# Routing weights of the second mixture: broadcast by transfers from DRAM instead of by a selection product on TensorE

## The diff under test

The routing phase turns `comb` in float32 (32 x 2048) and stores it to a DRAM tensor. The expert phase has no selection product and no selection matrix: for each routed expert the SyncE queue loads its row of 512 weights from DRAM to all 128 partitions, into one of four buffers, and VectorE's second multiply reads that buffer in SBUF instead of `CB` in PSUM. The load of an expert's row stands in SyncE's order behind the load of its matrices and waits until the multiply that used the buffer is done. The counts of `full_done` are shifted by the new initial value; what they wait for is the same.

```diff
@@ group_route_phase
-        parts = ph.sb("parts", [P, NT, 3, E32], BF16)
+        combT = ph.sb("combT", [E32, N])
-        T = ph.ps("T", [3 * E32, 2, 2 * S], BF16)
+        T = ph.ps("T", [E32, 4, S])
+            @block.sync
+            def _(sp):
+                for q in range(NT // TPB):
+                    sp.wait_ge(taken, q + 1)
+                    sp.dma_start(k.comb[:, q * S:(q + 1) * S], combT[:, q * S:(q + 1) * S]).then_inc(stored, 16)
+                sp.wait_ge(stored, 16 * (NT // TPB))
...
-                        mm = nc.tensor.transpose(T[:, q % 2, i * P:(i + 1) * P], parts[:, t].rearrange("p a e -> p (a e)"),
-                                                 k.identb[:])
+                        mm = nc.tensor.transpose(T[:, q, i * P:(i + 1) * P], comb[:, q * TPB + i, :], k.identf[:])
...
-                    nc.scalar.copy(r.combT[:, q * S:(q + 1) * S], T[:, q % 2, 0:S]).then_inc(taken, 1)
+                    nc.scalar.copy(combT[:, q * S:(q + 1) * S], T[:, q, :]).then_inc(taken, 1)
...
-                step.after(v.tensor_scalar(comb[:], comb[:], SCALE1, None, ALU.mult))
-                step.after(v.tensor_copy(parts[:, :, 0, :], comb[:]))
-                step.after(v.tensor_tensor(comb[:], comb[:], parts[:, :, 0, :], ALU.subtract))
-                step.after(v.tensor_copy(parts[:, :, 1, :], comb[:]))
-                v.tensor_tensor(parts[:, :, 2, :], comb[:], parts[:, :, 1, :], ALU.subtract).then_inc(parts_ready, 1)
+                v.tensor_scalar(comb[:], comb[:], SCALE1, None, ALU.mult).then_inc(comb_ready, 1)
@@ gated_experts_phase
-        picks = ph.sb("picks", [3 * E32, E32, P])
-        pick = ph.sb("pick", [3 * E32, E32, P], BF16)
+        NCB = 4
+        comb = ph.sb("comb", [P, NCB, S])
-        CB = ph.ps("CB", [P, 2, S])
...
-                sp.dma_start(picks[:], io["c_pick"]).then_inc(p_loaded, 16)
                 with sp.Fori(0, NC) as c:
                     for e in range(NE):
                         sp.wait_ge(w_split, c * NE + slot_before(e) + NW + 1)
                         sp.dma_start(raw[:, e % NW], io["w_gated"][e]).then_inc(w_loaded[e % NW], 16)
-                sp.wait_ge(p_loaded, 16)
+                        if e < E32:
+                            sp.wait_ge(full_done, c * NE + e + (1 + SHARED if e >= NCB else 1))
+                            sp.dma_start(comb[:, e % NCB, :], k.comb[e:e + 1, bass.ds(c * S, S)].to_broadcast([P, S])
+                                         ).then_inc(comb_loaded[e % NCB], 16)
...
                     for w, ps in ((wg, G), (wu, U)):
                         for kd in range(KD):
-                            product(nc, ps[:, e % 2, :], w[:, kd, :], k.xnT[:, kd, bass.ds(c * S, S)], kd == 0, kd == KD - 1)
-                    mm = nc.tensor.matmul(CB[:, e % 2, :], pick[:, e % E32, :], r.combT[:, bass.ds(c * S, S)],
-                                          start=True, stop=True)
+                            mm = product(nc, ps[:, e % 2, :], w[:, kd, :], k.xnT[:, kd, bass.ds(c * S, S)], kd == 0, kd == KD - 1)
                     mm.then_inc(gu_ready, 1)
...
-                pe.wait_ge(p_ready, 1)
...
-                        nc.vector.tensor_tensor(full[:, i, :], prod[:, i, :], CB[:, i, :], ALU.mult).then_inc(full_done, 1)
+                        dve.wait_ge(comb_loaded[e % NCB], c * (16 * (E32 // NCB)) + (e // NCB) * 16 + 16)
+                        nc.vector.tensor_tensor(full[:, i, :], prod[:, i, :], comb[:, e % NCB, :], ALU.mult).then_inc(full_done, 1)
...
-                dve.wait_ge(p_loaded, 16)
-                nc.vector.tensor_copy(pick[:], picks[:]).then_inc(p_ready, 1)
```

More of the change, by code:

```diff
@@ L1924, in group_route_phase @@
         sums = ph.sb("sums", [P, NT])
-        parts = ph.sb("parts", [P, NT, 3, E32], BF16)
+        combT = ph.sb("combT", [E32, N])
         L = ph.ps("L", [P, NT, E32])
-        T = ph.ps("T", [3 * E32, 2, 2 * S], BF16)
-        l_ready, sig_done, dve_step, parts_ready, turned, taken = (
-            ph.sem(n) for n in ("l_ready", "sig_done", "dve_step", "parts_ready", "turned", "taken"))
+        T = ph.ps("T", [E32, 4, S])
+        l_ready, sig_done, dve_step, comb_ready, turned, taken, stored = (
+            ph.sem(n) for n in ("l_ready", "sig_done", "dve_step", "comb_ready", "turned", "taken", "stored"))
         with nc.Block() as block:
+            @block.sync
[4 more added lines that the diff above has]
+                sp.wait_ge(stored, 16 * (NT // TPB))
             @block.tensor
@@ L1934, in _ @@
                 turn_logits(nc, k, w.logitsT, L, E32).then_inc(l_ready, 1)
-                pe.wait_ge(parts_ready, 1)
+                pe.wait_ge(comb_ready, 1)
                 for q in range(NT // TPB):
-                    if q >= 2:
-                        pe.wait_ge(taken, q - 1)
                     for i in range(TPB):
-                        t = q * TPB + i
-                        mm = nc.tensor.transpose(T[:, q % 2, i * P:(i + 1) * P], parts[:, t].rearrange("p a e -> p (a e)"),
-                                                 k.identb[:])
+                        mm = nc.tensor.transpose(T[:, q, i * P:(i + 1) * P], comb[:, q * TPB + i, :], k.identf[:])
                     mm.then_inc(turned, 1)
@@ L2035, in gated_experts_phase @@
         hid = Pair.of(ph, "hid", [P, NHID, S])
-        picks = ph.sb("picks", [3 * E32, E32, P])
-        pick = ph.sb("pick", [3 * E32, E32, P], BF16)
+        NCB = 4
+        comb = ph.sb("comb", [P, NCB, S])
         G, U = ph.ps("G", [P, 2, S]), ph.ps("U", [P, 2, S])
-        CB = ph.ps("CB", [P, 2, S])
         Y = ph.ps("Y", [P, 2, 2, D])
-        p_loaded, p_ready = ph.sem("p_loaded"), ph.sem("p_ready")
+        comb_loaded = [ph.sem(f"comb_loaded{i}") for i in range(NCB)]
         w_loaded = [ph.sem(f"w_loaded{i}") for i in range(NW)]
@@ L2071, in up @@
                     pe.wait_ge(w_split, c * NE + e + NW + 1)
-                    pe.wait_ge(full_done, c * NE + e + 1)
+                    pe.wait_ge(full_done, c * NE + e + NCB + SHARED - 1)
                     for w, ps in ((wg, G), (wu, U)):
                         for kd in range(KD):
-                            product(nc, ps[:, e % 2, :], w[:, kd, :], k.xnT[:, kd, bass.ds(c * S, S)], kd == 0, kd == KD - 1)
-                    mm = nc.tensor.matmul(CB[:, e % 2, :], pick[:, e % E32, :], r.combT[:, bass.ds(c * S, S)],
-                                          start=True, stop=True)
+                            mm = product(nc, ps[:, e % 2, :], w[:, kd, :], k.xnT[:, kd, bass.ds(c * S, S)], kd == 0, kd == KD - 1)
                     mm.then_inc(gu_ready, 1)
@@ L2108, in hidden_high @@
                 def hidden_high(c, e):
-                    act.wait_ge(full_done, c * NE + e + 3)
+                    act.wait_ge(full_done, c * NE + e + NCB + SHARED + 1)
                     act.wait_ge(down_done, c * NE + slot_before(e, NHID) + NW + 1)
@@ L2147, in hidden_low @@
                     low_part(nc.vector, hid[:, e % NHID, :], full[:, e % 2, :]).then_inc(hid_done, 1)
-                dve.sem_inc(full_done, 2)
+                dve.sem_inc(full_done, NCB + SHARED)
                 dve.sem_inc(prod_done, 2)
@@ L2168, in gated_moe @@
         r = Routes()
-        r.combT = ph.sb("combT", [3 * E32, N], BF16)
         w = Weights(ph)
@@ L2238, in program @@
         k.xg = nc.dram_tensor("xg", (8 * 640, D), F32, kind="Internal").ap()
+        k.comb = nc.dram_tensor("comb", (E32, N), F32, kind="Internal").ap()
         k.yg = nc.dram_tensor("yg", (8 * 640, D), F32, kind="Internal").ap()
@@ L2313, in constants @@
     c["c_iota"] = np.broadcast_to(np.arange(32, dtype=np.float32), (P, 32)).copy()
-    c["c_pick"] = np.ascontiguousarray(np.broadcast_to((np.arange(3 * E32)[:, None] % E32 == np.arange(E32)[None, :])[:, :, None],
-                                                       (3 * E32, E32, P))).astype(np.float32)
     inv_freq = (1.0 / np.float32(10000.0) ** (np.arange(0, DH, 2, dtype=np.float32) / np.float32(DH))).astype(np.float32)
```

## The program it belongs to

```python
def _L1_ffn_ref(hidden_states, gate_w, gate_bias, w_gate, w_up, w_down, sh_gate, sh_up, sh_down):
    E, H, I, G, TKG, TOPK, NSH, SCALE = 32, 256, 128, 8, 4, 8, 2, 2.5
    h = hidden_states.reshape(-1, Hd)
    scores = jax.nn.sigmoid(h.astype(jnp.float32) @ gate_w.T)
    ...
    tkw = jnp.take_along_axis(scores, tki, axis=1)
    tkw = tkw / (tkw.sum(-1, keepdims=True) + 1e-20)
    tkw = tkw * SCALE
    combine = (jax.nn.one_hot(tki, E, dtype=tkw.dtype) * tkw[..., None]).sum(1)
    g = jax.nn.silu(jnp.einsum('th,eih->tei', h, w_gate))
    u = jnp.einsum('th,eih->tei', h, w_up)
    routed = jnp.einsum('tei,ehi->th', g * u * combine[:, :, None], w_down)
    sg = jax.nn.silu(h @ sh_gate.T)
    shared = sg * (h @ sh_up.T) @ sh_down.T
    return (routed + shared).reshape(B, S, Hd)
```

## Where the time went without the edit

| | |
|---|---|
| time, median of 3 runs | 2828.33 us (2825.16 to 2829.62) |
| profiled execution: its time, and the span of the profile | 2839.09 us, 2837.3 us |
| granted TensorE clock over the span | 0.872 of full speed |
| whole span, busy: TensorE, VectorE, ScalarE, GpSimd | 79%, 63%, 42%, 30% |
| expert loop of the second mixture | about 1062 to 1678 us of the span |
| in it, from 1370 to 1525 us: TensorE, VectorE, ScalarE, GpSimd busy | 151.29, 109.21, 70.72, 64.57 us |
| same stretch: granted clock, share of the DMA engines, GB/s | 1.00, 0.27, 86 |

### Profiler output for the unedited kernel

The page is one execution under the profiler, slowest core; times in us unless marked ns, Lnnn a source line. Parts: engine busy times, 40 slices in busy tenths (PEclk is TensorE's granted clock), DMA queues, the critical chain, the costliest instruction groups (busy, mean ns, idle before and its releaser), DMA issues. The chain is left out here.

```text
span 2837.3 us, 40279 instructions
## 1 busy us (share of the span) xinstructions
PE 2235.4 (79%) x13814; PEld 1657.7 (58%) x13818; DVE 1777.8 (63%) x3598; ACT 1191.4 (42%) x1685; POOL 844.0 (30%) x689
## 2 busy tenths in 40 slices
PE   6898729976998729999999978999826928709992
PEld 4433429975433428888888865333425927609992
DVE  4697439876797466767676773676344746716663
ACT  3476316642376324444444434565413503314440
POOL 4111233334111214434344434000243244151114
PEclk7799759987899759999999988999767969859996
DMA  4432027734421012222222225221015321043213
GB/s 141 141 100 68 17 98 245 229 101 124 115 70 47 10 50 90 79 94 89 84 90 86 89 87 168 63 58 37 6 48 176 129 70 50 23 153 132 96 53 98
DMA packets 168979, 262.76 MB, mean 93 GB/s; under 512 B 22752, under 2 KB 103033, under 8 KB 168752
## 3 DMA queue, kind: packets, MB, share of 16 engines
q1 hardware_dynamic: 161168, 242.59, 27.2%
q0 software_dynamic: 7680, 18.52, 2.2%
HBM read 206.49 MB, written 55.05 MB: 92 GB/s over the span
## 5 line engine op out<-in xcount | busy, mean ns | idle before, releaser
L814 ACT ACTIVATE att_probs<-att_ST 128x1024 f32<-128x1024 f32 x384 | 378.3, 1023 | 210.4 <-PE att_ST L675 104.9
L76 POOL TENSOR_TENSOR experts_W_low<-experts_raw,experts_W_high 128x768 fp32r<-128x768 f32 x136 | 251.3, 1849 | 417.6 <-ACT experts_W_high L2106 417.6
L775 DVE TENSOR_REDUCE att_M<-att_SA 128x1 f32<-128x512 f32 x512 | 318.7, 683 | 81.2 <-PE att_SA L660 79.3
L76 DVE TENSOR_TENSOR experts_hid_low<-experts_full,experts_hid_high 128x512 fp32r<-128x512 f32 x136 | 244.8, 1800 | 105.5 <-ACT experts_hid_high L2111 105.5
L660 PE MATMUL att_SA<-att_Ks,att_Qs 48*128 48x512 f32 x768 | 280.2, 517 | 20.1 <-DMA att_Qs<-qparts 8.1
L76 POOL TENSOR_TENSOR matrices_W_low<-matrices_raw,matrices_W_high 128x2048 fp32r<-128x2048 f32 x29 | 133.8, 4615 | 368.3 <-ACT matrices_W_high L1764 368.3
L81 PE MATMUL experts_Y<-matrices_W_high,experts_hT_high 128*128 128x256 f32 x768 | 227.1, 296 | 1.5 <-DVE experts_hT_low L76 1.5
L675 PE MATMUL att_ST<-att_Qs,att_Ks 50*128 50x512 f32 x768 | 189.9, 470 | 46.3 <-DMA att_Qs<-att_mT 22.3
L660 PEld LDWEIGHTS att_SA<-att_Ks,att_Qs 48*128 48x128 f32 x768 | 113.9, 195 | 185.8 <-DVE att_M L775 111.6
L712 PE MATMUL att_O<-att_probs,att_Vg 128*32 128x512 f32 x1536 | 215.7, 635 | 1.6 <-ACT att_probs L814 1.6
L83 PE MATMUL experts_Y<-matrices_W_high,experts_hT_low 128*128 128x256 f32 x768 | 214.6, 279 | 0.0
(11 more groups left out here) (374 smaller groups left out, 6040.5 us busy)
## 6 DMA issues: line engine op xcount, KB each, us to landing
experts_raw<-in_w_gated SPq DMA_DIRECT2D x136, 384.0 KB, 3.0
matrices_raw<-in_L_ffn_w SPq DMA_DIRECT2D x32, 1024.0 KB, 7.0
matrices_raw<-in_L_ffn_W SPq DMA_DIRECT2D x16, 1024.0 KB, 7.0
kparts<-att_probs SPq DMA_DIRECT2D x48, 256.0 KB
qparts<-att_probs SPq DMA_DIRECT2D x48, 256.0 KB
att_Ks<-kparts SPq DMA_DIRECT2D x96, 128.0 KB, 2.9
att_Qs<-qparts SPq DMA_DIRECT2D x96, 128.0 KB, 3.2
matrices_raw<-in_L_ffn_c_fc SPq DMA_DIRECT2D x8, 1024.0 KB, 6.2
```

The costliest lines, as they stand in the source:

```text
L76: return vector.tensor_tensor(pair.low, full, pair.high.bitcast(F32), ALU.subtract)
L775: ins = nc.vector.tensor_reduce(M[:, G % 2, c:c + 1], SA[:, at % RING, :], AX.X, ALU.max)
L814: nc.scalar.activation(probs[:, kt % 2, j2], ST[:, j2], ACT.Exp).then_inc(exp_done, 1)
```

## Timing with the edit

The kernel now needs 0.51% less time.

| | before | changed |
|---|---|---|
| time, median of 5 runs | 2828.33 us (2825.16 to 2833.04) | 2815.98 us (2810.39 to 2817.30) |
| ratio, 95% interval | | 0.9949 (0.9932 to 0.9965) |
| profiled execution: its time, span | 2839.09, 2837.3 us | 2815.98, 2814.2 us |
| first transpose of the logits to the first product of the experts | 1008.6 to 1061.9: 53.3 us | 1003.0 to 1050.2: 47.2 us |
| first product of the experts to the last add of `Y` | 1061.9 to 1677.7: 615.8 us | 1050.2 to 1654.2: 604.0 us |

The kernel became faster by 0.5%, 12 us by the medians; 38 us were forecast. Behind the last add the two profiles take the same time (1159.6 and 1160.0 us). Ahead of the stage they are 5.6 us apart (1008.6 and 1003.0 us), where the change touches nothing: the profiled execution of the kernel before was itself 11 us above that kernel's median.

A forecast was written before the change was run, and what follows sets the result against it. TensorE, working without gaps in the four loop passes over the 34 gated experts, was taken as the bound. 2828.3 - 31 (selection product) - 7 (start of the stage) = 2790 us, between 2778 and 2811.

The forecast's parts named there:

- the removed product: Expert loop, TensorE: without the selection product each expert takes 0.23 us less, times 136: 31 us, all on the path.
- the start of the stage: Before the experts' first product: selection matrix gone and four VectorE steps fewer, less the stores and their wait; net 7 us gained.
- The step that failed: Expert loop, VectorE: the second multiply, reading SBUF instead of PSUM, was taken at the same 0.69 us.
- 0.48 us of slack an expert: Expert loop: VectorE waits 0.48 us each for the activation, more than 0.23 us, so TensorE stays the bound.
- the subtraction's 1.8 us and its cause: Expert loop: VectorE's low-part subtraction takes 1.8 us because it overlaps GpSimd's, but is timed by TensorE.
- The transfers were hidden: Expert loop: broadcasts of 256 KB per expert beside 384 KB of weights, issued about four experts ahead, queues a quarter busy: hidden.
- the rival that I had named as the strongest: Expert loop: 128 reads of one 2 KB DRAM row make loads need 4.6 us an expert; about 2855 us; slower 0.04.
- the weights without the selection matrix ahead of them: Start of the stage: weights first in the queue, TensorE held 8 us instead of 15.2; 7 us gained.
- four VectorE steps: Routing: four VectorE steps of some 0.7 us each leave.
- the stores: Start of the stage: the stores and their wait give about 3 us back.

## Afterwards

### Why the prediction was right in direction and wrong in size

The forecast was 2790 us (2778 to 2811) from 2828.3: 31 us for the removed product and 7 at the start of the stage. Measured were 2816 us, above that range.

**The main cause.** The expert loop gained 11.8 us where 31 were forecast, because a ring of three engines (ScalarE, GpSimd, VectorE) now sets its pace. The changed kernel's second multiply reads both inputs from SBUF, and when GpSimd's subtraction of the matrices starts ahead of it, it ends only 0.55 us after GpSimd: 2.3 us instead of 0.69. Behind it stand, in ScalarE's fixed order, the high part of the hidden values, the next silu and the next matrices' conversion, which releases GpSimd's next subtraction, which again starts 0.06 us ahead of the next multiply. Once round is 4.34 us (0.04 + 0.52 + 0.49 + 0.90 + 1.84 + 0.55), while TensorE alone needs 4.18. With the multiply reading ones in PSUM and every transfer kept the kernel took 2792 us, and the multiply took 0.69 us although GpSimd again started 0.06 us ahead of it; with only the order of the factors changed, so that the PSUM factor comes last, 2791 us.

**The price of the removed matmul was right.** I had read 0.23 us an expert from the starts of the matmuls on TensorE. With the selection product alone taken out of the kernel before, an expert took 4.18 us instead of 4.41 and the kernel 2801 us, 29 less than the 2830 us of the kernel before on the same chip. Its stage gained 27.8 us of the 31: at three pass starts its mean granted clock was 0.79 for 8 us, and each time it took 1.8 us longer from one pass start to the next than in the kernel that reads ones in PSUM, whose clock was 1.00 there.

**The step that failed** was one clause: the second multiply "reads SBUF instead of PSUM; I take it at the same 0.69 us". It was 2.3 us. With it fell the step that VectorE has 0.48 us of slack an expert and so follows TensorE: the slack had been counted with the old duration. The loss is 0.155 us (4.335 less 4.180) in each of 136 experts, 21 us, and the three kernels that kept every transfer and brought the multiply back to 0.69 us (0.72 in the mean of one) took 21 to 25 us less than the changed kernel.

The profile of before held a warning. VectorE's low-part subtraction, also with both inputs in SBUF, took 1.93 us beside GpSimd and 0.69 where GpSimd was idle, while the multiplies with one input in PSUM took 0.69 throughout. I had quoted the subtraction's 1.8 us and its cause, and used it for the operation that had the property and not for the one to which the change gave it. But the warning was a partial one, as the old timeline shows:

```profile
1402.21 1.85 POOL L76 TENSOR_TENSOR experts_W_low<-experts_raw,experts_W_high 128x768 fp32r<-128x768 f32 x1 [2.56 <-ACT experts_W_high L2106]
...
1402.68 1.93 DVE L76 TENSOR_TENSOR experts_hid_low<-experts_full,experts_hid_high 128x512 fp32r<-128x512 f32 x1 [0.78 <-ACT experts_hid_high L2111]
...
1405.62 0.69 DVE L2143 TENSOR_TENSOR experts_full<-experts_prod,experts_CB 128x512 f32<-128x512 f32 x1
...
1406.62 1.85 POOL L76 TENSOR_TENSOR experts_W_low<-experts_raw,experts_W_high 128x768 fp32r<-128x768 f32 x1 [2.56 <-ACT experts_W_high L2106]
```

The second multiply, from 1405.62 to 1406.31, fell between two subtractions of GpSimd. In the old trace the two overlap only at the first two experts of each pass, in 8 of 128 multiplies. It is from there that the changed kernel's ring starts, and it then keeps the two together to the end of the pass.

The Trainium skill, "SBUF — State Buffer", section "Who interferes with whom", says that a VectorE instruction with two SBUF inputs and a GpSimd instruction that reads SBUF exclude each other, that one with at most one SBUF input, outside the two-port performance modes, does not contend, and that the order of issue decides which of them blocks. The traces agree on all three: 2.3 us against 0.69 for the multiply, 0.69 with the PSUM factor although GpSimd was running when it started, and GpSimd at 2.33 us instead of 1.84 where VectorE was first by 0.05 us. The exclusion is not quite whole in them: the held multiply ends 0.55 us after GpSimd, less than the 0.69 us that it takes alone.

**What decided whether the ring closed** was a tenth of a microsecond. At the first expert of a pass the two instructions start almost together. In the changed kernel the wait for the transfer stands between the multiplies and needs a register sum of its own there; the sum starts when the first multiply has ended, the multiplies start 0.82 us apart, and GpSimd is first by 0.06. With that wait moved ahead of both multiplies they start 0.72 us apart, VectorE is first, and the kernel takes 2795 us with all transfers and the operand in SBUF. With nearly all transfers removed the same pair showed itself: 2799 us with a constant wait, 2820 us with a register sum between the multiplies. The SBUF operand was needed for the loss but wasn't enough for it. Why the loop frees itself after the second expert where VectorE is first was not followed up.

**The transfers were hidden, as forecast.** They raised the traffic in the loop from 86 to 145 GB/s and the landing of the weights from 3.0 to 4.2 us; the kernels with all 128 of them in which the ring did not close ran at the same 4.18 us an expert as those with four or none. That reading 2 KB of DRAM 128 times would be slow, the rival that I had named as the strongest, didn't happen: a row landed 3.7 us after its issue, and it is issued when the multiply four experts earlier ends, some 15 us before its use (4 x 4.34 less the 2.3 of the multiply).

**The start of the stage** gained 6.1 us by the two profiles (53.3 to 47.2 us from the first transpose of the logits to the first product of the experts) where 7 were forecast: near in sum, with terms that were off and made up for each other. The forecast was 7 us for the weights without the selection matrix ahead of them, 3 for four VectorE steps, and 3 given back by the stores. From the first issue of weights to the first product it is 7.4 us instead of 13.8, 6.4 gained. The four steps took 2.3 us, as two of them take 0.43 and not 0.7. Between the last copy of the turned weights and that issue stand 2.3 us instead of 0.8, so the stores give back 1.5. And the transposes in float32 take 3.6 us instead of 2.5, a term that the forecast had not.

What the profiles give in sum is 10.5 us within the passes (0.077 x 136), 6.1 at the start and about 1 between the passes, 18 us; the ratio of the times says 10 to 19 us of 2828. The 1 us between the passes is not the change's: in the kernel before, the granted clock was 0.80 at the start of the second pass and 1.00 at the next two, and the first pass start was 1.5 us further from the second than the second from the third.

### What to carry to other kernels

When a change moves an operand of a VectorE two-input instruction from PSUM to SBUF, look first at whether GpSimd works on SBUF at that time, not only in the middle of the loop but also at its first iterations, and price the instruction at what is left of GpSimd's plus about 0.5 us (here 1.83 - 0.06 + 0.55 = 2.32). A row of the same form in the old profile shows that the two meet (1.93 us against 0.69). If a product has three factors and one of them is in PSUM, put that one into the multiply that would otherwise run beside GpSimd: here that was worth 25 us. Where an in-order engine hands work to both, trace the whole ring before calling another engine the bound, and keep waits with computed values out of the gap between two dependent instructions.

### What was not expected of the hardware

- An instruction that is held by the other engine is recorded as busy, not as waiting: 2.3 us of "busy" for a multiply that takes 0.69. VectorE's busy time rose from 109 to 123 us in a stretch of 155 us with no more work to do.
- With a multiply whose inputs are both in SBUF the loop has two stable periods, 4.18 and 4.34 us an expert, with the same matmuls, multiplies and subtractions. 0.1 us at the first expert of a pass chooses, and the period then lasts to the end of the pass: with VectorE first, the second expert was still held once (1.62 us) and then no more; with GpSimd first, the shortest of 128 multiplies took 2.24 us.
- One register sum more in front of a VectorE instruction moved its start by 0.10 us (0.72 to 0.82) where VectorE's queue was waiting for nothing else.
